# Attention on one core: sums of every second key tile in two parts of 256 queries, scores issued one at a time

## The edit

In `unit`, the loop goes over two key tiles at a time. Each score tile has its own wait and is issued alone. The sums of the key tile ahead of the two are one block as before; those of the first of the two are two blocks of 256 queries each, for all four heads. So there are three blocks of sums and four wide groups between eight score tiles, in the order of the code. `last_unit` is as before.

```diff
--- before.py
+++ after.py
@@ -535,17 +535,20 @@
 
                 pe.wait_ge(q_in[g], c * (16 * PLACES) + 16 * PLACES)
 
-            def sum_over(u, g, kt, turn=True):
-
-                if kt == 0:
+            def sum_over(u, g, kt, turn=True, cols=slice(0, CH)):
+
+                if kt == 0 and cols.start == 0:
 
                     pe.wait_ge(sums_free, u + 1)
-
-                pe.wait_ge(exps_done, u * SLOTS + slot(kt * HG + HG - 1, turn) + 1 + BANKS)
+                if cols.start == 0:
+
+                    pe.wait_ge(exps_done, u * SLOTS + slot(kt * HG + HG - 1, turn) + 1 + BANKS)
                 for j in range(HG):
-                    last = pe.matmul(sums[32 * j:32 * j + HD + 1, :], v_all[:, g, kt, j], probs[(kt * HG + j) % RING][:],
-                                     start=(kt == 0), stop=(kt == KT - 1))
-                last.then_inc(probs_free, 1)
+                    last = pe.matmul(sums[32 * j:32 * j + HD + 1, cols], v_all[:, g, kt, j],
+                                     probs[(kt * HG + j) % RING][:, cols],
+                                     start=(kt == 0 and cols.start == 0), stop=(kt == KT - 1 and cols.stop == CH))
+                if cols.stop == CH:
+                    last.then_inc(probs_free, 1)
 
             def last_unit(g):
 
@@ -593,30 +596,50 @@
 
                 u = c * NG + g
 
+                def score(n):
+
+                    s = slot(n, left > 0)
+                    pe.wait_ge(exps_done, u * SLOTS + s + 1)
+                    j, e = n % HG // PAIR, n % PAIR
+                    rows = slice(e * HALF, e * HALF + SLOT)
+                    pe.matmul(scores[s % BANKS][:], k_all[rows, g * GP + j, n // HG * P:(n // HG + 1) * P],
+                              q_sb[g][rows, j], start=True, stop=True).then_inc(scored, 1)
+
+                def turn_at(n):
+                    if n == TURN_AT and left > 0:
+
+                        pe.wait_ge(exps_done, u * SLOTS + n + 1)
+                        max_turn(u + 1, n % BANKS, scored)
+
+                def sums_of_previous(kt, cols=slice(0, CH)):
+                    if kt > 0:
+                        sum_over(u, g, kt - 1, left > 0, cols)
+                    elif not first:
+                        sum_over(u - 1, (g - 1) % NG, KT - 1, True, cols)
+
                 pe.wait_ge(shift_in, u * 96 + 192)
-                for kt in range(KT):
-                    groups = groups_beside(c, g, kt, left)
-                    for j in range(GP):
-                        n = kt * HG + j * PAIR
-
-                        if j == GP - 1 and groups:
-                            for group in groups:
-                                max_group(*group)
-                        if n == TURN_AT and left > 0:
-
-                            pe.wait_ge(exps_done, u * SLOTS + n + 1)
-                            max_turn(u + 1, n % BANKS, scored)
-                        s = slot(n, left > 0)
-
-                        pe.wait_ge(exps_done, u * SLOTS + s + PAIR)
-                        for e in range(PAIR):
-                            rows = slice(e * HALF, e * HALF + SLOT)
-                            pe.matmul(scores[(s + e) % BANKS][:], k_all[rows, g * GP + j, kt * P:(kt + 1) * P],
-                                      q_sb[g][rows, j], start=True, stop=True).then_inc(scored, 1)
-                    if kt > 0:
-                        sum_over(u, g, kt - 1, left > 0)
-                    elif not first:
-                        sum_over(u - 1, (g - 1) % NG, KT - 1)
+                for kt in range(0, KT, 2):
+                    n, groups = kt * HG, groups_beside(c, g, kt, left) + groups_beside(c, g, kt + 1, left)
+                    score(n)
+                    score(n + 1)
+                    for group in groups[:1]:
+                        max_group(*group)
+                    score(n + 2)
+                    sums_of_previous(kt)
+                    score(n + 3)
+                    score(n + 4)
+                    for group in groups[1:2]:
+                        max_group(*group)
+                    score(n + 5)
+                    for group in groups[2:3]:
+                        max_group(*group)
+                    sums_of_previous(kt + 1, slice(0, CH // 2))
+                    turn_at(n + 6)
+                    score(n + 6)
+                    score(n + 7)
+                    sums_of_previous(kt + 1, slice(CH // 2, CH))
+                    for group in groups[3:]:
+                        max_group(*group)
 
             pe.wait_ge(ident_set, 2)
             for n in range(MAXG):
```

## What the kernel has to compute

```python
scores = softmax(einsum('bhqd,bhkd->bhqk', q, k) * inv_scale, axis=-1)
out = einsum('bhqk,bhkd->bhqd', scores, v)
```

## The kernel as it stood

| | |
|---|---|
| median of 3 runs | 3697.26 us (3695.97 to 3701.8) |
| profiled execution, its own time | 3695.36 us |
| its span | 3693.8 us |
| TensorE matmul (PE) busy | 3455.4 us, 94% |
| TensorE weight load (PEld) busy | 1500.0 us, 41% |
| VectorE (DVE) busy | 2933.3 us, 79% |
| ScalarE (ACT) busy | 2450.6 us, 66% |

### Its profile

One profiled execution on the slowest core, in us unless ns is written; L12 is line 12 of the kernel. 1 busy time (PEld: TensorE's weight loads), 2 busy tenths in 40 slices (PEclk: granted clock), 3 DMA queues, 4 the chain that ended last, 5 costly groups with the idle time before them and its releaser, 6 DMA issues. The chain is left out here.

```text
span 3693.8 us, 52030 instructions
## 1 busy us (share of the span) xinstructions
PE 3455.4 (94%) x20194; PEld 1500.0 (41%) x20194; DVE 2933.3 (79%) x3204; ACT 2450.6 (66%) x4472; POOL 244.4 (7%) x440
## 2 busy tenths in 40 slices
PE   8579999999999999999999999999999799999999
PEld 3223333333333333333333333333332278888887
DVE  6599999999999999999999999999997045555554
ACT  2108888888888888888888888888888622222222
POOL 3200000000000000000000000000000011111100
PEclk8759999999999999999999999999999899999999
DMA  8910000000000010001000100000000231111100
GB/s 208 218 26 13 12 14 11 24 13 13 13 24 21 11 58 14 13 11 60 11 13 17 28 13 13 13 13 13 12 9 4 59 146 42 35 36 36 36 18 12
DMA packets 64088, 125.10 MB, mean 34 GB/s; under 512 B 13447, under 2 KB 25800, under 8 KB 62648
## 3 DMA queue, kind: packets, MB, share of 16 engines
q1 hardware_dynamic: 54920, 102.49, 10.0%
q0 software_dynamic: 8928, 19.35, 1.9%
HBM read 90.59 MB, written 41.16 MB: 36 GB/s over the span
## 5 line engine op out<-in xcount | busy, mean ns | idle before, releaser
L697 DVE TENSOR_REDUCE group_max<-wide 128x2 f32<-128x1024 f32 x2048 | 2408.8, 1219 | 231.2 <-PE wide L521 226.7
L668 ACT ACTIVATE probs<-scores 128x512 f32<-128x512 f32 x4046 | 2202.0, 600 | 436.6 <-PE scores L614 343.4
L614 PE MATMUL scores<-q_sb,k_all 51*128 51x512 f32 x3968 | 989.0, 495 | 97.7 <-ACT probs L668 24.4
L546 PE MATMUL sums<-probs,v_all 128*17 128x512 f32 x8192 | 1078.7, 598 | 1.2 <-ACT probs L668 0.9
L521 PE MATMUL wide<-k_all,q_sb 48*128 48x512 f32 x4096 | 815.8, 456 | 69.8 <-DVE group_max L697 43.5
L614 PEld LDWEIGHTS scores<-q_sb,k_all 51*128 51x128 f32 x3968 | 369.9, 183 | 1233.6 <-ACT probs L668 1204.3
L521 PEld LDWEIGHTS wide<-k_all,q_sb 48*128 48x128 f32 x4096 | 393.4, 189 | 406.0 <-DVE group_max L697 377.1
L1070 ACT ACTIVATE whole_hid<-acc,scale 128x512 f32<-128x512 f32 x128 | 84.7, 689 | 321.7 <-PE acc L951 319.9
L951 PE MATMUL acc<-hid_b,h2T 128*128 128x512 f32 x1024 | 241.6, 397 | 0.0
L951 PE MATMUL acc<-hid_a,h1T 128*128 128x512 f32 x1024 | 240.2, 394 | 0.0
L546 PEld LDWEIGHTS sums<-probs,v_all 128*17 128x17 f32 x8192 | 135.6, 95 | 253.3 <-ACT probs L668 151.3
(11 more groups left out here) (89 smaller groups left out, 1250.9 us busy)
## 6 DMA issues: line engine op xcount, KB each, us to landing
k_all<-k_parts SPq DMA_DIRECT2D x96, 128.0 KB, 5.1
q_sb<-q_parts SPq DMA_DIRECT2D x192, 64.0 KB, 2.9
q_parts<-parts SPq DMA_DIRECT2D x16, 512.0 KB, 5.8
k_parts<-parts SPq DMA_DIRECT2D x16, 512.0 KB, 6.3
heads<-mixed SPq DMA_DIRECT2D x32, 256.0 KB, 2.6
heads_sb<-heads SPq DMA_DIRECT2D x8, 1024.0 KB, 4.9
shares<-shares_dram POOLq DMA_DIRECT2D x112, 64.0 KB, 2.3
xt<-in_xT SPq DMA_DIRECT2D x8, 512.0 KB, 6.6
```

The source lines that it names most:

```text
L546: last = pe.matmul(sums[32 * j:32 * j + HD + 1, :], v_all[:, g, kt, j], probs[(kt * HG + j) % RING][:], start=(kt == 0), stop=(kt == KT - 1))
L614: pe.matmul(scores[(s + e) % BANKS][:], k_all[rows, g * GP + j, kt * P:(kt + 1) * P], q_sb[g][rows, j], start=True, stop=True).then_inc(sc ...
L668: act.activation(probs[n % RING][:], bank, ACT.Exp, scale=INV_SCALE)\
L697: dve.reduce_max(group_max[:, n], wide[n % 2][:], AX_X).then_inc(wide_free, 1)
```

## Timing with the edit

Change in run time: -3.1%.

| | before | after |
|---|---|---|
| median of 4 runs | 3698.36 us | 3582.24 us (3580.36 to 3585.12) |
| ratio | | 0.9686, 95% interval 0.9669 to 0.9703 |
| span of the profiled execution | 3693.8 us | 3583.5 us |
| TensorE matmul (PE) busy | 3455.4 us, 94% | 3440.7 us, 96% |
| TensorE weight load (PEld) busy | 1500.0 us, 41% | 1692.9 us, 47% |

A forecast was written before the change was run, and what follows sets the result against it. TensorE was taken as the bound: its terms sum to 4.96 us for two key tiles against 5.20, so 992 rounds save 0.12 us each, 119 us, giving 3578 us; about 10 us kept back for turns makes 3588 us, range 3525 to 3660.

The forecast's parts named there:

- Where the gain comes from: Before the full block all three score banks are filled, about 1.7 us of ScalarE's work; the other block is cut.
- The sum: TensorE's work in two key tiles of the attention stage: 4.96 us, against 5.20 us before.
- full block: The uncut block of sums in two key tiles holds TensorE 0.98 us.
- two half blocks: Each half keeps the loads' 0.13 us and half of the remaining 0.85: estimated 0.55 us each, 1.10 us on TensorE.
- three pairs of scores: Three neighbouring pairs of scores, at 0.34 us a pair, hold TensorE 1.02 us in two key tiles.
- two single scores: Two scores issued singly, at an estimated 0.25 us each, hold TensorE 0.50 us in two key tiles.
- four wide groups: Four wide groups in two key tiles, sized from a pair's 0.34 us, hold TensorE 1.36 us.
- The turns: Where units turn, remaining waits were allowed about 10 us of the whole time.
- TensorE becomes the bound: In two key tiles TensorE's 4.96 us exceeds VectorE's 4.71 and ScalarE's 4.54, so TensorE limits the new pass.
- ScalarE's floor: ScalarE needs at least 4.54 us for the 8 score tiles of two key tiles, 0.57 us each.
- The other side: At uneven wide groups TensorE waits for VectorE, ScalarE runs dry: 5.26 us, about 3727 us; chance of slower 0.10.

## Review

### Why the prediction was right, and which of its steps were off

The main cause stated outright: ScalarE, which empties three banks of scores, went without scores for 1.08 us in two key tiles before and does so for 0.77 us in the changed kernel. Eight tiles of exponentials in two runs, when fed, take 4.12 us (runs of four in 2.06 us with single waits alone; a run of three in 1.57 and one of five in 2.56 us with the new order uncut), and two key tiles took 5.20 us before and take 4.89 us now. Before, TensorE's in-order block of sums, 0.98 us long, came when at most two scores lay ready, and both scores of a pair waited until the second one's bank was free: ScalarE stood 0.33 us behind each block and 0.21 us more inside each run of four. Now three scores are issued ahead of the full block, and the other block is split by two scores: ScalarE stands 0.31 us behind the full block, 0.22 us behind the first half, and 0.24 us inside the run of five, which takes 2.80 in place of 2.56 us. These 0.31 us between two turns (a turn is where one unit ends and the next begins) are 0.23 us on the mean of 30 units with their turns, and 480 passes of two key tiles make 110 us of them, nearly all of the 110.3 us between the two profiled executions. The medians of all runs differ by 116 us.

**Where the gain comes from** was forecast as three banks filled ahead of the full block, and a shorter second block. The runs show that, in the new order, it takes both the single waits and the cut. Single waits alone in the old order: 3692.47 us, no gain. The cut alone: 3798.01 us. Order and single waits without the cut: 3726.22 us. Order and cut with the old waits in pairs: 3891.27 us, in one execution. All together: 3582.24 us. Whether single waits and the cut would do in the old order was not run. And the three banks do not quite cover the full block: the 0.31 us behind it are nearly the 0.33 us of before. What went is the other waiting.

**The sum** of what TensorE has to do in two key tiles was 4.96 us, with 5.00 us measured on the mean of 30 units, and the forecast 3588 us, with 3582.24 measured. Its terms against one pass of 4.89 us in the trace of the changed kernel (1519.28 to 1524.17):

| term | forecast | starts in the trace |
|---|---|---|
| full block | 0.98 | 0.98 |
| two half blocks | 1.10 | 0.56 + 0.56 = 1.12 |
| three pairs of scores | 1.02 | 0.33 + 0.42 + 0.24 = 0.99 |
| two single scores | 0.50 | 0.24 + 0.31 = 0.55 |
| four wide groups | 1.36 | 0.24 + 0.43 + 0.34 + 0.24 = 1.25 |

The halves were right. The wide groups were sized 0.11 us too high, since 0.34 us was the spacing between two pairs, and two of them now have a single score behind them, which follows after 0.24 us. So a pass between two turns is shorter than the sum: four in a row (1504.53 to 1524.17) take 4.91 us each.

The turns were sized too low. 16 passes of 4.91 us are 78.56 us, and a unit takes 80.00; before, 16 of 5.20 us were 83.20, and a unit took 83.66. The difference of 0.98 us makes 30 us over 31 units, where the prediction kept back 10 us. That the two misses nearly cancel is luck, and it is why the time came out so close. Part of the longer turns is new. The waits of the changed kernel from 1400 to 1600 us (us in total, times, longest):

```profile
PEld sums L547 <- ACT mixed L674: 1.3, 2, 0.7
PE sums L547 <- ACT mixed L674: 0.7, 2, 0.3
```

The first half of a unit's sums now comes right behind the exponential that it needs, and the copy of the last unit's sums stands between them on ScalarE. So at each turn TensorE's weight load waits 0.65 us and its matmuls 0.33 us, 10.3 us of the latter over the 31 turns; the kernel before has one such wait in its whole trace. Another part are the passes in which VectorE has an instruction of 0.41 us to run beside its reductions: one of them took 5.08 us.

**"TensorE becomes the bound"** is the step that failed: TensorE does not hold the new pass alone. Taking half a block, 0.55 us of its work, out of 15 of a unit's 16 passes, 256 us in all, brought 42 us; halving the columns of VectorE's reductions, with all of TensorE's work left in, brought 51 us. What the sum left out are the waits of TensorE's queue for the other two engines. In the timeline of the changed kernel the second of two wide groups close to each other waits for VectorE (1520.08), and the half block behind it starts 1.24 us after the pair of scores ahead (1519.28 to 1520.52). With the halved reductions that wait is gone, but the half block still starts 1.18 us after the pair: it needs the exponential of that pair's first score, which ends only 0.05 us before. And with the half block left out, a later score finds its bank taken and waits 0.58 us for ScalarE. Busy time could not tell this. The Trainium skill, "Trainium Kernel Development and Optimization", section Performance Expectations, warns that matmul busy time is a bad measure of how far a kernel is from its limit, matmuls being pipelined; the trace agrees: with single waits alone the rows said 99.61% busy in place of 95.70%, at an unchanged time.

**ScalarE's floor** for eight tiles was put at 4.54 us, 0.57 a tile, from a row of four that held 0.21 us of hidden waiting. Two fed runs take 4.12 us, and without a break it is less: the last unit, whose scores have five banks and which has no maxima beside it, makes 124 of them without a break in 60.9 us (2755.47 to 2816.39 us in the changed kernel), 3.93 us for eight. The floor bounded nothing, so the sum did not suffer; but by it one would have thought ScalarE nearly full, and it is not.

**The other side**, that TensorE would stand for VectorE at the unevenly placed wide groups and lose the gain, is there in small: the second of the two close groups waits for VectorE with its load idle 0.28 us, and beside the run with halved reductions the start behind it is 0.06 us late, where 0.3 us would have cost the gain. The whole of VectorE's share is larger than that, by the 51 us that halving its reductions brought.

### What to carry to other kernels

In this kernel, an in-order engine that feeds another through a few buffers needed its long blocks placed where all buffers had just been filled, and cut where they could not be; the wait had to be for one buffer, not for two. Try such pieces together as well as alone: three of the four part-way kernels here were slower than the kernel before. And add up starts, not busy shares, and ask of each start what it waited for, before an engine is called the bound.

### What the runs showed of the hardware

- Exponentials of 128x512 overlap: one lasts 0.60 us, but in a run that is fed each further one adds 0.49 us (three in 1.57, five in 2.56 us, 124 in 60.9 us in the last unit). A short wait inside a run shows as no idle time in the merged rows, only as a longer run (four in 2.27 in place of 2.06 us). The Trainium skill, "ScalarE: Activation LUTs", section What ACT_TABLE_LOAD costs, says that back-to-back activations overlap by about 93 ns; here it is a little more, 0.60 - 0.49 = 0.11 us.
- A block of sums for four heads takes 0.98 us from its start to the next for 512 queries and 0.56 us for 256: cutting it costs 0.14 us for the two, though the number of instructions doubles.
